# Far tail transposes behind the next far fill, two jobs at other places, the last pair's roots on VectorE

## The diff under test

Three things. First, in steps that end a group or hold a tail job (216 of 256), the far tile's tail transposes move on TensorE from before the next step's first fill (far) to behind it, the near tile's transposes are cut by the second fill, and on VectorE the product with the far tail moves behind the next far maximum. Second, the near tile's n_turn goes from head 13 to head 14, ahead of the group's values, and `factors` goes from head 1 to head 0. Third, the last pair's inverse roots and normalisation run on VectorE in place of GpSimd, in an order of their own, and the check of the largest sum (`worst`) is done before the end. Parts of the diff that only follow from this are left out.

```diff
-            HEAD_JOBS = {1: ("back", FAR), 3: ("back", NEAR), 13: ("n_turn", NEAR)}
+            HEAD_JOBS = {1: ("back", FAR), 3: ("back", NEAR)}
+            EARLY_JOBS = {14: ("n_turn", NEAR)}
...
+            def far_tail_late(s):
+
+                return group_after(s) is not None or job_after(s, TAIL_JOBS) is not None
...
# TensorE
                         fill(s, 0)
-                        if s > 0:
+                        if s > 0 and far_tail_late(s - 1):
+                            turn_tail(FAR, s - 1)
                             turn(NEAR, s - 1)
+                            fill(s, 1)
                             turn_tail(NEAR, s - 1)
-                        fill(s, 1)
+                        else:
+                            if s > 0:
+                                turn(NEAR, s - 1)
+                                turn_tail(NEAR, s - 1)
+                            fill(s, 1)
                         fill(s, 2)
+                        if job_after(s, EARLY_JOBS):
+                            head_job(*job_after(s, EARLY_JOBS))
                         if group_after(s):
                             values(*group_after(s), 0)
                         fill(s, 3)
...
                         turn(FAR, s)
                         if group_after(s):
                             values(*group_after(s), 1)
-                            fill(s, 4)
+                        if job_after(s, TAIL_JOBS):
+                            tail_job(*job_after(s, TAIL_JOBS))
+                        if not far_tail_late(s):
                             turn_tail(FAR, s)
-                        elif job_after(s, TAIL_JOBS):
-                            tail_job(*job_after(s, TAIL_JOBS))
-                            fill(s, 4)
-                            turn_tail(FAR, s)
-                        else:
-                            turn_tail(FAR, s)
-                            fill(s, 4)
+                        fill(s, 4)
...
# GpSimd
-                    for p in range(NPAIR):
+                    for p in range(NPAIR - 1):
...
# VectorE
+                    def inverse_root(side):
+
+                        v, half, y, w = (b[:, side:side + 1] for b in (var_e, var_h, rstd, root_t))
+                        serial(nc.vector.tensor_scalar(v, mv2[:, side, 1:2], EPS, None, ALU.add))
+                        serial(nc.vector.tensor_scalar(half, v, -0.5, None, ALU.mult))
+                        serial(nc.vector.tensor_scalar(y.bitcast(mybir.dt.int32), v.bitcast(mybir.dt.int32),
+                                                       -0.5, 1597463007.0, ALU.mult, ALU.add))
+                        for _ in range(4):
+                            serial(nc.vector.scalar_tensor_tensor(w, y, half, y, ALU.mult, ALU.mult))
+                            serial(nc.vector.scalar_tensor_tensor(y, w, 1.5, y, ALU.add, ALU.mult))
...
                     for s in range(NSTEP):
                         maximum(FAR, s)
                         if s > 0:
+                            if far_tail_late(s - 1):
+                                decay_tail(FAR, s - 1)
                             decay(NEAR, s - 1)
                             decay_tail(NEAR, s - 1)
                         maximum(NEAR, s)
                         p, h = step_of(s)
                         if p > 0:
+                            if h == 0:
+                                factors(p - 1)
                             row_sums(h, p - 1)
+                        if job_after(s, EARLY_JOBS):
+                            head_job(*job_after(s, EARLY_JOBS))
...
-                        decay_tail(FAR, s)
+                        if not far_tail_late(s):
+                            decay_tail(FAR, s)
...
+                    for side in (FAR, NEAR):
+                        residual(side, p)
+                        spread(side, p)
+                        statistics(side, p)
+                        dve.wait_ge(stats_done, 2 * p + side + 1)
+                        inverse_root(side)
+                        nc.vector.tensor_scalar(y_sb[:, side, :], xb[:, p % 2, side, :], mv2[:, side, 0:1], rstd[:, side:side + 1],
+                                                ALU.subtract, ALU.mult).then_inc(norm_ready, 1)
+                    for side in (FAR, NEAR):
+                        copy_n(side, p)
+                    for side in (FAR, NEAR):
+                        result(side, p)
```

More of the change, by code:

```diff
@@ L696, in has_tail @@
                 return blocks(tile_of(s // NH, side)) > HEAD
[L698 to L701, removed]
             def group_after(s):
@@ L718, in job_after @@
                 return table[h] + (p - 1,) if p > 0 and h in table else None
+            def far_tail_late(s):
+                return group_after(s) is not None or job_after(s, TAIL_JOBS) is not None
             for s in range(NSTEP):
                 if s > 0:
-                    next_unit(NEAR, s - 1)
+                    if far_tail_late(s - 1):
+                        next_tail("unit", FAR, s - 1)
+                    next_turn("unit", NEAR, s - 1)
+                    if has_tail(NEAR, s - 1):
+                        next_tail("unit", NEAR, s - 1)
+                if job_after(s, EARLY_JOBS):
+                    next_turn(*job_after(s, EARLY_JOBS))
                 if group_after(s):
@@ L726, in attention_fast @@
                     next_turn(*job_after(s, HEAD_JOBS))
+                next_turn("unit", FAR, s)
                 if job_after(s, TAIL_JOBS):
                     next_tail(*job_after(s, TAIL_JOBS))
-                next_unit(FAR, s)
-            next_unit(NEAR, NSTEP - 1)
+                if not far_tail_late(s):
+                    next_tail("unit", FAR, s)
+            next_tail("unit", FAR, NSTEP - 1)
+            next_turn("unit", NEAR, NSTEP - 1)
+            if has_tail(NEAR, NSTEP - 1):
+                next_tail("unit", NEAR, NSTEP - 1)
             for side in (FAR, NEAR):
                 next_tail("group", side, NSTEP // HG - 1)
-            for kind, side in HEAD_JOBS.values():
+            for kind, side in list(HEAD_JOBS.values()) + list(EARLY_JOBS.values()):
                 next_turn(kind, side, NPAIR - 1)
@@ L1005, in _ @@
                             values(*group_after(s), 1)
-                            fill(s, 4)
+                        if job_after(s, TAIL_JOBS):
+                            tail_job(*job_after(s, TAIL_JOBS))
+                        if not far_tail_late(s):
                             turn_tail(FAR, s)
-                        elif job_after(s, TAIL_JOBS):
-                            tail_job(*job_after(s, TAIL_JOBS))
-                            fill(s, 4)
-                            turn_tail(FAR, s)
-                        else:
-                            turn_tail(FAR, s)
-                            fill(s, 4)
+                        fill(s, 4)
+                    turn_tail(FAR, NSTEP - 1)
                     pe.wait_ge(exp_done, PER * NSTEP)
@@ L1023, in _ @@
                             head_job(*HEAD_JOBS[h], NPAIR - 1)
+                        if h in EARLY_JOBS:
+                            head_job(*EARLY_JOBS[h], NPAIR - 1)
                         if h in TAIL_JOBS:
                             tail_job(*TAIL_JOBS[h], NPAIR - 1)
-                    pe.wait_ge(worst_done, 1)
-                    pe.wait_ge(turn_free, len(turn_no))
-                    nc.tensor.transpose(t_ps[0:1, 0:P], worst_row[:], ident[:]).then_inc(worst_turned, 1)
+                        if h == 9:
+                            pe.wait_ge(worst_done, 1)
+                            nc.tensor.transpose(s_ps[0:1, 0, 0:P], worst_row[:], ident[:]).then_inc(worst_turned, 1)
                 @block.scalar
@@ L1088, in _ @@
                             nc.gpsimd.tensor_tensor(x2, x2, f_bias[:], ALU.add).then_inc(bias_added, 1)
+                    for side in (FAR, NEAR):
+                        pool.wait_ge(norm_ready, 2 * (NPAIR - 1) + side + 1)
+                        x2 = xb[:, (NPAIR - 1) % 2, side, :]
+                        nc.gpsimd.tensor_tensor(x2, x2, f_bias[:], ALU.add).then_inc(bias_added, 1)
                 smalls = [0]
@@ L1185, in head_job @@
                         if kind == "back":
-                            if side == FAR:
-                                factors(p)
                             finish(side, p)
@@ L1226, in _ @@
                             tail_job(*job_after(s, TAIL_JOBS))
-                        decay_tail(FAR, s)
+                        if not far_tail_late(s):
+                            decay_tail(FAR, s)
+                    decay_tail(FAR, NSTEP - 1)
                     decay(NEAR, NSTEP - 1)
@@ L1231, in _ @@
                     group_to_sb(NEAR, NSTEP // HG - 1)
[L1232 to L1237, removed]
+                    p = NPAIR - 1
+                    factors(p)
+                    for side in (FAR, NEAR):
+                        head_job("back", side, p)
+                    copy_y(p)
```

(8 more changed lines are left out.)

## The program it belongs to

```python
h = _layernorm(x) * (1 + ca) + sa
# attention, on q, k, v = split(h @ W_attn)
att = einsum('bhqd,bhkd->bhqk', q, k) / sqrt(hd)
att = softmax(where(causal, att, -inf))
att = att * decay_weight_matrix(T)
y = einsum('bhqk,bhkd->bhqd', att, v)
x = x + ga * (y @ W_proj)
h = _layernorm(x) * (1 + cb) + sb
x = x + gb * (h @ W.T + b + h @ lilora_weight.T)
```

## Where the time went without the edit

| what | us |
|---|---|
| time, median of three runs | 1460.86 (1460.83 to 1461.68) |
| profiled execution, its own time | 1462.86 |
| its span | 1460.6 |
| busy: TensorE matmul / VectorE / ScalarE / GpSimd | 1260.3 / 936.9 / 1289.9 / 203.1 |
| ScalarE busy in 300 to 600, 600 to 900, 900 to 1200 us | 292.4, 293.0, 292.6 of 300 each |
| ScalarE waiting for VectorE's maxima, 200 to 1430 us | 16.3 in 57 waits |
| ScalarE waiting for TensorE's fills, 200 to 1430 us | 7.8 in 22 waits |
| last exponential's end / last result's end | about 1425.5 / 1454.0 |
| one VectorE operation of 128 x 256 in the drain | 0.42 |
| granted TensorE clock in 1440 to 1461 us | 0.50 (1.2 GHz) |

### Profiler output for the unedited kernel

One profiled execution on the slowest core, in us unless ns is written; L12 is line 12 of the kernel. 1 busy time (PEld: TensorE's weight loads), 2 busy tenths in 40 slices (PEclk: granted clock), 3 DMA queues, 4 the chain that ended last, 5 costly groups with the idle time before them and its releaser, 6 DMA issues.

```text
span 1460.6 us, 28808 instructions
## 1 busy us (share of the span) xinstructions
PE 1260.3 (86%) x11067; PEld 747.5 (51%) x11067; DVE 936.9 (64%) x2058; ACT 1289.9 (88%) x2628; POOL 203.1 (14%) x429
## 2 busy tenths in 40 slices
PE   7995488999999999989998999999998988888773
PEld 5552245555555555555555555555555554444442
DVE  4853366766776767777676767767767766655552
ACT  2543499999999999999999999999999999999990
POOL 0322000020202020201111020202020111102022
PEclk9997699999999999999999999999999999999995
DMA  4797400000000000000100000010000010000000
GB/s 144 240 309 270 132 12 12 19 11 23 14 26 19 26 20 27 20 26 20 27 20 18 18 15 23 19 27 19 27 16 27 16 27 16 20 17 11 21 4 13
DMA packets 94448, 64.63 MB, mean 44 GB/s; under 512 B 59595, under 2 KB 89570, under 8 KB 94306
## 3 DMA queue, kind: packets, MB, share of 16 engines
q1 hardware_dynamic: 94306, 62.75, 14.3%
HBM read 41.74 MB, written 20.97 MB: 43 GB/s over the span
## 4 chain that ended last, share of the span: by engine, by line
PE 39%; DVE 19%; ACT 19%; issue 5%; POOL 1%; ACTq 0%; DVEq 0%
PE fast_s_ps L866 14%; ACT fast_s_ps L1052 10%; ACT fast_probs L1052 9%; PE fast_t_ps L923 8%; DVE fast_negmax L1107 6%; PE fast_t_ps L892 6%; PE fast_t_ps L908 6%; DVE fast_probsT L1126 5%; PE fast_t_ps L952 4%; DVE fast_probsT L1116 3%; DVE fast_xb L1182 1%; DVE fast_y_sb L1145 1%; DVE fast_xb L1159 1%; DVE fast_tT L1152 1%; DVE fast_tT L1176 1%
## 5 line engine op out<-in xcount | busy, mean ns | idle before, releaser
L1052 ACT ACTIVATE fast_s_ps<-fast_s_ps,fast_negmax 128x1024 f32<-128x1024 f32 (+4 forms) x768 | 789.5, 1032 | 8.6 <-PE fast_s_ps L866 8.1
L866 PE MATMUL fast_s_ps<-k_stack,fast_q_stack 96*128 96x512 bf16 (+3 forms) x2448 | 667.9, 353 | 94.4 <-ACT fast_probs L1052 60.2
L1052 ACT ACTIVATE fast_probs<-fast_s_ps,fast_negmax 128x640 f32<-128x640 f32 (+7 forms) x512 | 433.8, 847 | 21.4 <-DVE fast_negmax L1107 16.3
L1116 DVE TENSOR_TENSOR fast_probsT<-fast_t_ps,fast_dec_c 128x384 f32<-128x384 f32 (+2 forms) x512 | 276.7, 540 | 221.2 <-PE fast_t_ps L892 221.1
L866 PEld LDWEIGHTS fast_s_ps<-k_stack,fast_q_stack 96*128 96x128 bf16 x2448 | 208.9, 98 | 337.2 <-ACT fast_probs L1052 112.8
L1107 DVE TENSOR_REDUCE fast_negmax<-fast_s_ps 128x1 f32<-128x512 f32 (+3 forms) x512 | 337.4, 659 | 38.3 <-PE fast_s_ps L875 26.1
L892 PE MATMUL fast_t_ps<-ident,fast_probs 128*128 128x128 f32 x1488 | 251.0, 275 | 28.0 <-DVE fast_y_sb L1145 19.4
L1126 DVE TENSOR_TENSOR fast_probsT<-fast_t_ps,fast_dec_c 128x256 f32<-128x256 f32 x464 | 192.5, 415 | 114.7 <-PE fast_t_ps L908 114.7
L892 PEld LDWEIGHTS fast_t_ps<-ident,fast_probs 128*128 128x128 f32 x1488 | 177.1, 141 | 78.0 <-DVE fast_y_sb L1145 26.5
L908 PE MATMUL fast_t_ps<-ident,fast_probs 128*128 128x128 f32 x912 | 195.5, 295 | 20.1 <-DVE fast_tT L1152 6.4
L923 PE MATMUL fast_t_ps<-fast_probsT,fast_vals 128*16 128x128 f32 x4800 | 179.7, 275 | 9.0 <-DVE fast_probsT L1126 4.5
(11 more groups left out here) (110 smaller groups left out, 723.5 us busy)
## 6 DMA issues: line engine op xcount, KB each, us to landing
parts_d<-part SPq DMA_DIRECT2D x24, 512.0 KB, 4.2
k_stack<-parts_d SPq DMA_DIRECT2D x96, 128.0 KB, 3.0
fast_q_stack<-parts_d SPq DMA_DIRECT2D x384, 32.0 KB, 2.1
fast_vals<-v_d SPq DMA_DIRECT2D x36, 128.0 KB, 2.5
xs<-x_dram SPq DMA_DIRECT2D x8, 512.0 KB, 6.5
v_d<-w SPq DMA_DIRECT2D x8, 512.0 KB, 5.5
fast_xb<-x_dram SPq DMA_DIRECT2D x32, 128.0 KB, 2.1
out_dram<-fast_xb SPq DMA_DIRECT2D x32, 128.0 KB, 1.9
```

What stands on the lines that cost most here:

```text
L866: return nc.tensor.matmul(s_ps[:, n % SLOTS, at:at + w], q, k_stack[:, h, k0:k0 + w], start=True, stop=stop)
L1052: nc.scalar.activation(dst, src, ACT.Exp, bias=negmax[:, p % 2, side, h:h + 1], scale=-1.0, accum_out=sums[:, p % 2, side, h, c:c + 1]).th ...
L1116: nc.vector.tensor_tensor(probsT[:, turned(side, s), 0:n, :], t_ps[:, 0:P * n].rearrange("p (b q) -> p b q", q=P), dec_c[:, WIN - nb:WIN - ...
```

## Timing with the edit

Change in run time: -3.3%.

| what | before | after |
|---|---|---|
| time, median of four runs, us | 1461.27 (1460.83 to 1462.53) | 1413.66 (1412.19 to 1414.48) |
| ratio to before, 95% interval | 1 | 0.9672 (0.9655 to 0.9688) |
| span of the profiled execution, us | 1460.6 | 1412.4 |
| first exponential's start to last one's start, us | 1258.93 | 1216.46 |
| last exponential's start to last result's end, us | 29.76 | 24.39 |

The kernel is 47.6 us faster (3.3%). The spans differ by 48.2 us: 42.5 in the step loop, 5.4 in the drain, 0.3 ahead of the loop.

A forecast was written before the change was run, and what follows sets the result against it. ScalarE's exponentials were taken to bound the step loop, busy about 292.6 of every 300 us. Sum: 1460.9 - 12 (loop) - 4.6 (drain) = 1444 us, 8 times in 10 between 1435 and 1454.

The forecast's parts named there:

- the size of the loss: Step loop, ScalarE: roughly 28 us lost, mostly the far tile's first exponential waiting for its maximum, 16.3 us over 57 waits.
- The added 0.1 us: Step loop: a flagged wait costs some 0.1 us more than its figure, as the accumulator read no longer overlaps.
- the job at head 13: Moving the near n_turn out of the step with two jobs takes most of the 0.69 us wait in 15 pairs.
- The near wait that was to return: VectorE does the far tail's 0.42 us before the near maximum, which had about 0.5 us slack; part returns as wait.
- The strongest way to slower: Step loop: near maximum too late in all 216 late steps, 0.1 us net each, 1478 us; chance of slower 0.04.
- The drain: Kernel's end: root and normalising on VectorE, far linear and near transposes in a row 0.6 us more; net 4.6 us off.
- the loop's 12 us: Step loop: of roughly 28 us that ScalarE loses, 12 us come back.

## Review

### Why the prediction was right in its direction and too small in its size

**The main cause.** The kernel went from 1461.3 to 1413.7 us mainly because the next step's far fill no longer stands on TensorE behind the far tail transposes, which wait for VectorE's copy of a finished group of heads or of a job, while VectorE takes the far maximum ahead of the far tail's product. Shown by putting both orders back in the changed kernel: 1440.4 us, 26.8 more. With only the far fill put back behind the far tail transposes on TensorE the changed kernel took 1467.6 us, with only the product put back ahead of the maximum on VectorE 1476.5, both slower than the kernel before, which took 1462.1 us beside them. The orders bring their gain only together. By the starts of the exponentials, 27.6 of the 42.5 us that the loop gained are the orders' and 14.9 those of the moved job and of the factors (the reciprocals of the row sums), which now come a head earlier.

**The step that failed: the size of the loss.** The prediction had the place of the loss right, the far maximum behind the far fill. It took 28 us as what ScalarE loses in the loop and counted 12 of it back. What can be followed of the 28 are the waits for maxima that the trace notes, 16.3 us in 57, with some 0.1 us added for each, 22 in sum; what the rest stands for it does not say. The starts of the exponentials show 57.5 us lost, 41.8 of it ahead of far first exponentials, and after the change 15.0 and 3.0; the loop gave back 42.5 us. The added 0.1 us was nearly right: at the 57 noted waits 7.4 us more were lost, 0.13 each. What was left out are 18.1 us at the other 198 far first exponentials, which have no noted wait. A gap of the kernel before shows the part under a note: from 1006.26 to 1007.47 the starts are 1.21 us apart where 0.87 is the floor, so 0.34 is lost and 0.20 noted. With both orders put back the same was seen again: 9.2 us noted, 35.1 lost. And since up to 10.4 of the 12 us were meant for the job at head 13 (most of 0.69 us in 15 pairs), only a few were left for the two orders, which were worth 26.8.

**The near wait that was to return: zero.** The prediction took part of the gain off because the far tail's 0.42 us moves between the far and the near maximum. The far maximum begins earlier, and the near one ended 0.06 us before its exponential in the step of pair 10, head 11; between 200 and 1380 us the view of waits has no wait for a maximum left, and the near tiles' first exponentials lose 0.1 us in sum. The strongest way to slower, 0.1 us at each of 216 near maxima, did not come about.

**The job at head 13.** The prediction gave it most of 0.69 us in 15 pairs, as a wait for the next far maximum. Putting the near n_turn (the transposes of the normalised rows) back at head 13 cost 8.8 us, 0.59 us for each of 15 pairs. The size came out, and partly by luck: in the new order the loss stood at another place, 9.6 us at the fifth exponentials of head 13, whose fill stands behind the job, and 1.2 at the far maxima of head 14. In the old order both were lost, 6.7 and 9.9 us, and the job was worth more than forecast. From the kernel before to the changed one with both old orders the loop shrinks from 1258.9 to 1244.0 us, by 14.9: 6.7 at the fifth exponentials of head 13, 7.7 at the far first ones of head 14, 2.4 at the fifth ones of head 1, where the factors had stood, and some 2 us more lost at other places. That the 2.4 us are the factors' is not shown: they were not put back by themselves, and the changed kernel loses 3.2 us at that place.

**The drain.** Forecast 4.6 us, measured 5.4. The root on VectorE took 2.36 us (estimate 2.5), both tiles 6.58 us (7.1), and the way from the near tile's normalised rows to the last result, with the far linear now in a row with the near transposes, grew by 0.77 us (0.6). Another 0.46 us came from TensorE's clock: the four transposes of y took 0.63 us after and 1.09 before, because the granted clock was still full there after the change (1.00, and 0.50 before).

**The sum.** 42.5 + 5.4 + 0.3 = 48.2 us of span. The chance of 0.91 for faster was on the right side; the range of 1435 to 1454 us lay wholly above 1413.7 because of one term, the loop's 12 us, which measured 42.5.

### What to carry to other kernels

When an engine is nearly saturated, take its loss from the spacing of the starts of its instructions, not from its busy share or the notes on idle time: here ScalarE was busy for 292.6 of 300 us (97.5%) with 16.3 us of noted waits for maxima, and had lost 57.5 us. In engines that run in order, put what feeds the bottleneck ahead of what waits for a third engine, on every engine of the chain: either half of that here made the kernel slower than it was. A transposition that waits for a bank in use holds what stands behind it too, so the order has to be checked down to the next fill: under VectorE's new order, with the far tail transposes back ahead of the far fill the kernel took 1467.6 us, and 1522.2 with the near ones back ahead of the second fill too.

### What was not expected of the hardware

ScalarE's durations grow while its work does not. This is the view of groups by form, ScalarE of the kernel after (busy, mean ns, then the idle time before):

```profile
L1071 ACT ACTIVATE fast_s_ps<-fast_s_ps,fast_negmax 128x1024 f32<-128x1024 f32 x576 | 698.8, 1227 | 3.7 <-PE fast_s_ps L877 3.2
L1071 ACT ACTIVATION_READ_ACCUMULATOR fast_s_ps<-fast_s_ps,fast_negmax 128x1 f32 x768 | 267.8, 349 | 0.0
```

The same exponential had a mean of 1097 ns before and the read 219 ns, and in both kernels the starts are 1.09 us apart (median). In the kernel after, the 1024-column duration creeps from 1.09 us at 170.92 to 1.27 at 199.14 with no wait between, and it falls back after a gap (from 1.34 us at 1158.31 to 1.09 at 1159.87, starts 1.56 us apart). So the sum of durations measures no cost here. The Trainium skill, page "ScalarE: Activation LUTs", section "What ACT_TABLE_LOAD costs", gives about 280 ns and 0.833 ns per column for an activation with a bias per partition, and an overlap of about 93 ns of successive ones. From that a spacing of 1.04 us at 1024 columns is an estimate; the trace has 1.09 for these exponentials, each with an accumulator read behind it, and the measured figure is the one that counts here. The slope agrees: from 128 to 1024 columns the spacing grows by 0.75 us, 0.837 ns per column.

TensorE's granted clock fell at another place of the same work. The view of windows of the kernel after (length, then the busy time of each engine, granted clock, share and rate of the transfers):

```profile
1388.00:1389.20 1.20, 0.63 (x4) 0.42 (x4) 0.39 (x2) 0.00 (x0) 0.00 (x0) 1.00 0.00 0
1389.20:1393.00 3.80, 2.84 (x6) 1.85 (x7) 1.62 (x6) 0.00 (x0) 0.00 (x0) 0.50 0.01 2
```

The transposes of y ran at the full clock (1.00 is 2.4 GHz), and the projection behind them at half of it. In the kernel before the clock was 0.50 already in the window with these transposes, 1431 to 1433 us. Ahead of them TensorE had been busy for 1.15 of 3.00 us in the kernel before (1428 to 1431, granted clock 0.93) and for 1.39 of 3.00 us in the kernel after (1385 to 1388, 1.00).
